# Token routing and expert tiles: the first divisions interleaved with the transposes back to channels, earlier row loads, and x transposes after the up product

## The diff under test

It has four parts. Of `back2(2)`, VectorE does chunks 0 and 1 first, then divides chunk 0, transposes chunk 2, divides chunk 1, transposes chunk 3 and adds the residual of chunk 0; the division of chunk 2 moves behind the routing of chunk 0, next to that of chunk 3. TensorE projects chunk 0 before it forms the numerators of chunk 2, where it did so after them, and ScalarE's copies are put in the same order. SyncE issues the rows of tiles 6 and 7 ahead of the second table read and from there on loads rows two tiles further ahead than weights. TensorE does the x transpose of tile t+3 after the up product of t+2 and before the down product of t, instead of before both.

```diff
@@ sync
             for t in range(3, U):
                 load_weights(t)
+            load_rows(U)
+            load_rows(U + 1)
             load_tiles(4 * U, TILES)
             for t in range(U, TILES):
-                load_rows(t)
                 load_weights(t)
+                if exists(t, 2):
+                    load_rows(t + 2)
@@ scalar
             for c in range(2):
                 q1_out(c)
-            o_copy(0, (0,))
-            for c in range(2, CH):
-                q1_out(c)
-            o_copy(0, (1,))
+            o_copy(0)
+            q1_out(2)
             o_copy(1)
+            q1_out(3)
@@ vector
-            def back2(ty):
+            def back2(ty, chunks=range(CH)):
...
-                for c in range(CH):
+                for c in chunks:
...
-            back2(2)
+            back2(2, (0, 1))
...
             norm1(0)
+            back2(2, (2,))
 
             dve.wait_ge(s_fill, 16)
             v.tensor_copy(padv[:, :, C + 1].bitcast(U32), const("pad")[:, 0:E].bitcast(U32)).then_inc(s_padrow, 1)
             norm1(1)
-            norm1(2)
+            back2(2, (3,))
             residual(0)
             for c in range(CH):
                 statistics(c)
...
                 row_parts(c)
                 if c == 0:
+                    norm1(2)
                     norm1(3)
@@ tensor
             back_to_channels(0, (1,))
+            project(0)
             numerators1(2)
-            project(0)
             back_to_channels(1)
             tokens(0)
             logits(0)
...
             def step(t, u, k, at):
+                if exists(at, 2):
+                    up(t + 2)
                 if exists(at, XB):
                     x_transpose(t + XB)
-                if exists(at, 2):
-                    up(t + 2)
                 down(t, held[t], u % 2)
```

## The program it belongs to

```python
def conv_branch(x):                       # x already normalised over channels
    qkv = conv1x1(x, w_qkv)
    agg = conv1x1_grouped(conv5x5_depthwise(qkv, w_dw), w_pw)
    q, k, v = split(concat([qkv, agg]))   # heads of 16
    q, k = relu(q), relu(k)
    v = concat([v, ones])
    vk = einsum('bhds,bhes->bhde', v, k)
    out = einsum('bhde,bhes->bhds', vk, q)
    out = out[:, :, :-1] / (out[:, :, -1:] + EPS)
    return batchnorm(conv1x1(out, w_proj))

def experts(x):                           # x already normalised per token
    top_w, top_idx = top_k(softmax(x @ W_g), 2)
    h = gelu(x @ w1[e] + b1[e])
    return sum over the two experts of top_w * (h @ w2[e] + b2[e])

x = x + conv_branch(ln_c(x))
t = to_tokens(x)
x = from_tokens(t + experts(ln_t(t)))
```

## Baseline

| | before |
|---|---|
| time, median of 3 (range) | 250.33 us (250.24 to 250.9) |
| time of the profiled execution | 251.82 us |
| span of the profiled execution | 250.0 us |
| mean granted TensorE clock | 0.904 of full speed |
| busy: PE, DVE, ACT, POOL | 78%, 69%, 48%, 58% |
| DMA | 31.25 MB, mean 125 GB/s |
| chain that ended last | DVE 23%, PE 18%, POOL 17%, issue 12%, SP queue 12%, DMA 9%, ACT 6% |

### Profiler output for the unedited kernel

How to read it: one execution, slowest core, us unless ns; L and a number is a source line. 1 busy time by engine, 2 the same in 40 slices (tenths; PEclk the granted TensorE clock), 3 DMA queues, 4 the chain that set the end, 5 groups by cost and what they waited for, 6 DMA issues and landing times.

```text
span 250.0 us, 5302 instructions
## 1 busy us (share of the span) xinstructions
PE 194.6 (78%) x1744; PEld 162.7 (65%) x1744; DVE 172.4 (69%) x524; ACT 119.7 (48%) x255; POOL 146.0 (58%) x150
## 2 busy tenths in 40 slices
PE   0289999999999989678538469039799899998761
PEld 0234988999899989655316333029699799997230
DVE  2979948283549632688778678707689799997462
ACT  2375058030600180335675667217688688885200
POOL 3049999779999821000577777601546566767250
PEclk9999999999999999999875559858999999999855
DMA  5900005142002002063011115145788787771473
GB/s 164 356 15 0 3 0 189 53 192 96 1 3 84 0 4 76 0 202 136 28 48 53 55 54 139 56 156 171 242 276 283 241 266 267 264 248 54 128 271 126
DMA packets 21258, 31.25 MB, mean 125 GB/s; under 512 B 3432, under 2 KB 10864, under 8 KB 21104
## 3 DMA queue, kind: packets, MB, share of 16 engines
q1 hardware_dynamic: 18096, 24.12, 28.7%
q0 software_dynamic: 2272, 4.69, 5.8%
q10 hardware_dynamic: 864, 2.10, 2.2%
HBM read 13.92 MB, written 6.73 MB: 83 GB/s over the span
## 4 chain that ended last, share of the span: by engine, by line
DVE 23%; PE 18%; POOL 17%; issue 12%; SPq 12%; DMA 9%; ACT 6%; ACTq 0%; DVEq 0%; POOLq 0%
POOL ar_t L332 15%; PE ps L1078 11%; SPq L391 5%; DVE ar_t L985 4%; SPq L386 4%; DMA bandf<-in_band 3%; DVE ar_t L998 3%; DMA ar_qf<-rank_rows 2%; ACT ar_t L607 2%; DMA xs<-expert_rows 2%; DVE w1p L973 2%; SPq L379 2%; PE ps L1105 2%; DVE ar_ln L754 2%; PE ps L1118 1%
## 5 line engine op out<-in xcount | busy, mean ns | idle before, releaser
L332 POOL TENSOR_TENSOR ar_t<-bandf,pwt 128x640 f32<-128x640 f32 (+1 forms) x56 | 61.1, 1130 | 13.2 <-DVE ar_ln L720 13.2
L479 POOL DMA_INDIRECT rank_rows<-ar_t,xs x39 | 38.8, 994 | 32.9 <-DVE ar_t L998 32.3
L1078 PEld LDWEIGHTS ps<-ar_x,ar_t 128*128 128x128 f32 x480 | 54.4, 190 | 1.8 <-issue 1.3
L1078 PE MATMUL ps<-ar_x,ar_t 128*128 128x128 f32 (+2 forms) x480 | 55.2, 274 | 0.3 <-POOL ar_t L332 0.3
L474 POOL DMA_INDIRECT expert_rows<-ar_t,rt x32 | 31.2, 975 | 35.5 <-DVE ar_t L923 26.7
L1031 PE MATMUL ps<-ar_ln 128*128 128x128 f16 x468 | 33.9, 225 | 0.0
L1286 PE MATMUL ps<-w2p,ar_t 128*128 x156 | 32.2, 273 | 0.9 <-DVE ar_t L998 0.9
L1031 PEld LDWEIGHTS ps<-ar_ln 128*128 128x128 f16 x468 | 29.3, 101 | 0.0
L987 DVE SCALAR_TENSOR_TENSOR ar_t<-ar_t 128x512 f16<-128x512 f32 x39 | 27.0, 692 | 1.3
L496 ACT ACTIVATE kvt<-ps 128x512 f32<-128x512 f32 x16 | 8.7, 597 | 38.5 <-PE ps L1093 29.5
L496 ACT ACTIVATE ar_t<-ps 128x512 f32<-128x512 f32 x39 | 23.3, 597 | 7.7 <-PE ps L1031 3.2
(11 more groups left out here) (147 smaller groups left out, 340.3 us busy)
## 6 DMA issues: line engine op xcount, KB each, us to landing
ar_ln<-w1p SPq DMA_DIRECT2D x39, 256.0 KB
xs<-expert_rows SPq DMA_DIRECT2D x39, 65.0 KB
wst<-in_w SPq DMA_DIRECT2D x8, 256.0 KB, 3.6
ar_ln<-in_w SPq DMA_DIRECT2D x4, 512.0 KB, 5.6
bandf<-in_band SPq DMA_DIRECT2D x3, 640.0 KB, 7.9
ar_ln<-in_x_tok SPq DMA_DIRECT2D x4, 256.0 KB, 4.2
ar_u<-in_x_ch ACTq DMA_DIRECT2D x1, 1024.0 KB, 4.8
ar_qf<-rank_rows SPq DMA_DIRECT2D x4, 256.0 KB, 4.5
```

The source lines that it names most:

```text
L332: ins = engine.tensor_tensor(out[:, o, g0:g1], band, w.unsqueeze(2).unsqueeze(3).broadcast_to(shape), ALU.mult)
L479: pool.indirect_dma_start(back_d, bass.IndirectOffsetOnAxis(ap=xs[t % XS][:, C + 1:C + 2].bitcast(U32), axis=0), yy[u], None).then_inc(s_y ...
L1078: ins = mm_(out[:, :, y0:y1], th[h % 2][:, at:at + P], xpv[ty][:, :, g, y0 + dy:y1 + dy], start=dy == 2, stop=dy == 1)
```

## On the chip

New time over old: 1.0223, so slower.

| | before | after |
|---|---|---|
| time, median of 6 (range) | 250.37 us (249.81 to 250.9) | 255.96 us (254.36 to 257.71) |
| ratio, 95% interval | | 1.0223 [1.0184, 1.0262], that is 5.6 us [4.6, 6.6] slower |
| time and span of the profiled execution | 251.82, 250.0 us | 254.36, 252.5 us |
| mean granted TensorE clock | 0.904 | 0.895 |

So this pair of traces differs by only 2.5 us: 4.6 us more in the routing, 1.5 us less in the tiles and 0.6 us less behind them. It shows where the loss is made, and not how large it is in the median.

The account below looks back on a forecast made before the run. The prediction took a serial chain through the routing, then tables and tiles, as the bound. It summed 250.3 + 5.2 (routing) - 1.2 (tiles) = 254.3 us, range 251.8 to 256.4.

Parts of the forecast that it names:

- The path: Routing: residual, tokens, statistics, choice, rows form a serial chain, then tables and tiles; what delays statistics(1) delays the end.
- The front: Routing start: dividing chunk 0 earlier gains about 0.9 us, chunk 2's numerators (1.17 us) eat it: about 0.
- The size of the loss behind chunk 0: Routing of chunk 1: late norm1(2) holds TensorE's queue, statistics(1) 3.0 us later; lower clock adds 2 us or more.
- The clock: TensorE before tokens(1): after about 7 us idle, three bursts take about 5 us instead of 2.9; 65%.
- The tiles: Expert tiles: rows two tiles ahead remove part of 4.0 us of row waits, weights become the next wait: 1.2 us off.

## Looking back

### Why the prediction was right about the routing and wrong about the tiles

Below, statistics(c) is VectorE's first step in the routing of chunk c. Numerators, transposes and tokens are the TensorE steps that the diff calls numerators, back_to_channels and tokens. A tile is one of the 39 expert tiles; for each, rows and first-layer weights are loaded, and TensorE transposes x and then forms the up product from both.

The change moved the division of chunk 2 behind the routing of chunk 0. That is the main cause of the 5.6 us [4.6, 6.6]: the kernel before with this one move and nothing else took 4.8 us more (ratio 1.0193 [1.0115, 1.027]), and the changed kernel with this one move undone only 1.1 us more (1.0044 [1.0003, 1.0086]).

- **The path.** The prediction said that a serial chain runs through the routing and that what delays the statistics of chunk 1 delays the end. Right: in the two traces they started at 128.01 us instead of 123.38, chunks 2 and 3 were 4.6 us late as well, and the first row load of the tiles left 4.6 us later. Nothing in between took any of it up.
- **The front is worth nothing.** Forecast: dividing chunk 0 earlier gains 0.9 us, and the numerators of chunk 2, now between projection and tokens, eat it. Right in the traces: statistics(0) moved from 113.00 to 112.78 us. No run has the new order at the front alone.
- **The size of the loss behind chunk 0.** Forecast: 3.0 us at full clock, and 2.2 us more for a lower clock, 5.2 in all. The 2.2 us stand in the sum whole, though they were given 65%; weighed by it the term would have been 4.4 us. In the traces the distance from statistics(0) to statistics(1) grew from 10.38 to 15.23 us, by 4.85. Two runs divide it. With the division of chunk 3 done twice in the kernel before, so that VectorE has one division more and nothing waits behind it on TensorE, the distance was 11.90 us: 1.5 us are the division itself. With the changed kernel and TensorE kept at full clock it was 13.23 us, 2.85 us more than before, close to the 3.0 forecast. The further 1.3 us are a round trip: the numerators of chunk 3 must now wait for the division of chunk 2. Two things then wait for them: on TensorE the transposes of chunk 2 and the tokens of chunk 1, which the forecast counted, and on VectorE the division of chunk 3, which stands ahead of statistics(1) and which it left out. At full clock both paths ended within about 0.2 us of each other (126.91 and 127.13 us), and the chain ran through the division. So that the forecast came out so close at full clock is in part luck. The last 2.0 us are the clock, and with it the path through TensorE is the longer one: VectorE then idled 0.94 us for the tokens.
- **The clock.** Forecast with 65%: TensorE idles for about 7 us and then works at the lower clock. Right: it idled 6.96 us, the granted clock from 117.5 to 127.7 us was 0.50, the lower of its two levels (1.2 GHz), and the numerators took 2.15 us instead of 1.17. With 48 transposes that nobody needs put into the wait, they took 1.17 us again and the kernel was 2.2 us slower than before instead of 5.6. The difference is 3.3 us where the traces give 2.0; the intervals of the two ratios (1.0184 to 1.0262 and 1.0056 to 1.0123) allow both.
- **The tiles: the term that failed.** Forecast: 1.2 us off, because rows two tiles ahead end part of TensorE's waits for them. The two tile changes together, put into the kernel before, gave a ratio of 0.9997 [0.9956, 1.0039], so about 0, at most 1.1 us faster, and not 1.2. The forecast reckoned with 4.0 us of waiting for rows, of which it took part; 1.3 us of them are waits at the second and third tile, whose row loads the change does not move, and behind those the kernel before waited 2.7 us. These waits did go, but in the four traces with both changes the up products waited 1.1 to 2.5 us in their place, and for their weights: the landing records of these traces put the last piece of the tile's weights 0.09 us before the end of each of the eleven waits. The longest of the changed kernel is that at 184.02 us, of 1.19 us: the weights had been issued at 179.96 and landed at 183.93 us. The first-layer weights come through the same queue, at 256 KB a tile beside 65 KB of rows. The forecast named this next wait and sized it too small.
- **What of it was right.** Rows further ahead alone, with the x transposes in their old place, took 0.9 us off (0.9963 [0.9932, 0.9994], that is 0.2 to 1.7 us), and its trace lists no wait of that kind. So 1.2 us for the rows alone lies within what was measured; that the new place of the x transposes costs nothing is the step in doubt. Whether it gives the 0.9 us back stays open: the two intervals overlap, both orders ran at 1.44 us a tile in the steady stretch, and the time from issue to landing of one tile's weights (tile 7) ranged from 2.2 to 4.5 us over six traces.
- **The rest.** The sum of the forecast was 4.0 us (254.3 us), the measured difference 5.6 us (255.96 us). Two errors partly cancel there: the routing lost 4.6 us and not 5.2, and the tiles gained about 0 and not 1.2. Put right, the sum gives 4.6 us, the lower end of the measured interval [4.6, 6.6], and 1.0 us stays without a cause. The changed kernel with the early division put back also took 1.1 us more than before, with the routing in step (statistics(1) at 123.35 us) and the tiles 0.6 us longer in its trace (69.3 against 68.7 us). What makes this rest was not found; the middle half of the executions of the kernel before alone spans 1.1 and 1.5 us in the two comparisons.

The Trainium skill, page "TensorE: Matmul & The Clock Gate", section "Part 1: The HAM clock gate (the "warmup" mystery)", says the clock rests at 1.2 GHz and that activity releases it. The run with the added transposes agrees: granted clock 1.00 from 118 to 130 us, and 0.50 in the changed kernel from 117.5 to 127.7 us.

### What to carry to other kernels

Before moving an instruction down on one engine, look for what waits for it on another engine and what stands behind that waiter in its program: here 1.5 us of VectorE work held a TensorE queue and cost 4.8 us. Look also for what on the first engine waits for that waiter in turn: here the division of chunk 3, ahead of statistics(1). When an engine will stand idle ahead of a burst on the critical path, price the burst at the lower clock too, and remember that filler work into an unused bank is a cheap way to measure that price. A wait seen for one of two loads on a queue is not all gain when that load is moved ahead; look at when the other load lands.

### What was not expected of the hardware

- The same code ran at either clock at the same place. After the same 3.00 us of idle, the tokens of chunk 1 took 0.66 us in the traces of the kernel before and of the changed kernel with the early division, and 1.12 us where only the tile changes, only the earlier rows, or only a second division of chunk 3 were in. A single trace at such a place can be off by half a microsecond for each short burst.
- The late division also gave clock back later. With it TensorE worked from 123.39 us on, the granted clock read 0.50 up to 127.7 us and 1.00 from 127.8 to 131 us, and the projection of chunk 2, at 128.62 us, took 1.96 us, against 3.33 us in the kernel before. It did not help, as that projection was not on the chain.
